# Vision-transformer block with routed experts: query, key and value from two-part rows and weights, bias as three bfloat16 rows, attention and experts in one block

**Profile.** How to read it: one execution, slowest core, us unless ns; L and a number is a source line. 1 busy time by engine, 2 the same in 40 slices (tenths; PEclk the granted TensorE clock), 3 DMA queues, 4 the chain that set the end, 5 groups by cost and what they waited for, 6 DMA issues and landing times. The chain is left out here.

```text
span 1293.5 us, 22968 instructions
## 1 busy us (share of the span) xinstructions
PE 1194.3 (92%) x7336; PEld 1075.4 (83%) x7336; DVE 921.2 (71%) x1346; ACT 529.3 (41%) x1614; POOL 872.8 (67%) x849
## 2 busy tenths in 40 slices
PE   5879999999999999999999987159999999999996
PEld 4668888888888888888888876159999999999995
DVE  2699999999999999999999995134444444444441
ACT  0434445444544454444544442123433343334331
POOL 1166789889898998988889898524444445444542
PEclk9989999999999999999999998669999999999998
DMA  9584020220211202112020000448777777777770
GB/s 293 213 142 165 1 96 24 92 99 14 99 47 68 99 13 99 59 56 99 14 101 14 13 16 14 159 160 264 228 258 250 262 241 256 251 256 245 253 255 11
DMA packets 71998, 171.36 MB, mean 132 GB/s; under 512 B 23727, under 2 KB 45468, under 8 KB 67314
## 3 DMA queue, kind: packets, MB, share of 16 engines
q1 hardware_dynamic: 62034, 150.85, 35.9%
q0 software_dynamic: 9888, 19.54, 4.4%
HBM read 142.42 MB, written 31.68 MB: 135 GB/s over the span
## 5 line engine op out<-in xcount | busy, mean ns | idle before, releaser
L739 POOL TENSOR_TENSOR at_av_prod<-at_weight,at_qv 128x1536 f32<-128x1536 f32 x196 | 438.8, 2259 | 64.2 <-PE at_p_yT L481 63.0
L568 DVE TENSOR_TENSOR at_qk_prod<-at_qv,at_p_k 128x2304 f32<-128x2304 f32 x98 | 250.0, 2551 | 25.6 <-ACT at_qv L540 20.1
L604 DVE TENSOR_REDUCE at_score<-at_qk_prod 128x288 f32<-128x2304 f32 x98 | 249.3, 2544 | 0.1
L926 POOL DMA_INDIRECT out<-experts_y_out,experts_token x108 | 109.6, 1015 | 182.4 <-DVE experts_y_out L973 180.3
L992 ACT ACTIVATE experts_hT<-experts_p_he,w 128x384 f32<-128x384 f32 x216 | 125.7, 582 | 230.8 <-PE experts_p_he L1018 225.0
L426 PE MATMUL at_p_h<-WT,x_sb 128*128 128x196 f32 x1176 | 217.1, 335 | 2.9 <-ACT at_unread L521 2.2
L1031 PE MATMUL experts_p_oe<-w,experts_hT 128*128 128x192 f32 x1296 | 216.6, 326 | 0.0
L481 PE MATMUL at_p_yT<-ident,at_av_prod 128*128 128x128 f32 x1764 | 212.1, 275 | 3.4 <-POOL at_av_prod L739 3.4
L1031 PEld LDWEIGHTS experts_p_oe<-w,experts_hT 128*128 128x128 f32 x1296 | 209.8, 190 | 0.0
L481 PEld LDWEIGHTS at_p_yT<-ident,at_av_prod 128*128 128x128 f32 x1764 | 201.7, 142 | 6.0 <-POOL at_av_prod L739 3.8
L1018 PE MATMUL experts_p_he<-experts_xn_part,w_part 128*128 128x384 f32 x1080 | 200.3, 343 | 1.8 <-DVE experts_xn_part L961 1.8
(11 more groups left out here) (126 smaller groups left out, 1428.5 us busy)
## 6 DMA issues: line engine op xcount, KB each, us to landing
w_part<-w_part SPq DMA_DIRECT2D x36, 1536.0 KB, 6.6
x_sb<-xT SPq DMA_DIRECT2D x84, 448.0 KB, 6.2
w<-w_rows SPq DMA_DIRECT2D x36, 675.0 KB, 3.9
experts_x_in<-rows SPq DMA_DIRECT2D x36, 288.0 KB, 3.3
experts_x_in<-rows SPq DMA_DIRECT2D x36, 103.5 KB, 3.0
w_part<-at_w_high SPq DMA_DIRECT2D x4, 768.0 KB, 4.9
w_part<-w SPq DMA_DIRECT2D x4, 768.0 KB, 6.8
w_rows<-w SPq DMA_DIRECT2D x4, 576.0 KB, 13.8
```

The lines of the kernel that those rows point to most:

```text
L568: nc.vector.tensor_tensor(qk_prod[:].rearrange("p (h k f) -> p h k f", h=HEADS, k=HEADS), q.broadcast_to([128, HEADS, HEADS, DV]), k.broad ...
L604: nc.vector.reduce_sum(score[t.parity][:, t.two * HEADS:(t.two + 1) * HEADS] .rearrange("p h k s -> p (h k s)"), qk_prod[:].rearrange("p ( ...
L739: last = nc.gpsimd.tensor_tensor(piece.rearrange("p (k h d) -> p k h d", k=HEADS, h=h1 - h0), w[:, :, h0:h1].broadcast_to(shape), v.unsque ...
L926: nc.gpsimd.indirect_dma_start(out, bass.IndirectOffsetOnAxis(ap=token[u][:, i:i + 1], axis=0), y_out[u][:, i, :], None, bounds_check=N - ...
```

**Starting point.**

| | before |
|---|---|
| median of 3 runs | 1294.18 us (1293.77 to 1300.01) |
| profiled execution / its span | 1295.7 us / 1293.5 us |
| TensorE matmul busy | 1194.3 us (92%) |
| VectorE busy | 921.2 us (71%) |
| GpSimd busy | 872.8 us (67%) |
| ScalarE busy | 529.3 us (41%) |
| mean granted TensorE clock | 0.97 |

**Task.**

```python
tokens = einsum('npd,hd->nph', patches, W) + b            # 768 -> 192
x = layernorm(h)
q, k, v = split(x @ W_attn.T, 3)                          # q, k: (B, N, 12, 2, 8), v: (B, N, 12, 16)
o1, o2 = softmax(q1 k1^T / sqrt(8)) v, softmax(q2 k2^T / sqrt(8)) v
y = (o1 - lam_full * o2) * (1 - LAMBDA_INIT)
h = h + y @ W_out.T
x = layernorm(h); expert = argmax(softmax(x @ gate_w + gate_b - gate_center))
h = h + (gelu(x @ w1[expert] + b1[expert]) @ w2[expert] + b2[expert])
```

**Change tried.**

- Query, key and value: the normalized row is transposed (128 + 2 x 64 columns, the last 64 features twice), its float32r rounding is kept as upper part, a matmul with minus the identity subtracts that in PSUM, and the remainder is the lower part. The weights are split ahead of the loop. Five float32r products over two halves of 288 columns (ten matmuls) replace two float32 matmuls of 384 and two of 192 columns; all go to one two-bank PSUM tile, so query, key and value of a tile start when VectorE is done with the key of the tile before.
- The patch bias is held as three bfloat16 pieces in rows 0, 32 and 64 of a zeroed tile of 96 rows, one bfloat16 matmul for one float32 matmul.
- TensorE's turn: transposes first, then patches, subtraction, sum over heads, ranks, query/key/value, and the output matmuls last. The row is normalized one step earlier (XN_AT) and the stages from the output on run one step less behind.
- The splits of the third and fourth expert's first weights move from steps 6 and 7 to 10 and 11, and their stores go behind the third group's patch loads.
- `attend` and `experts` share one block; the row loads wait for the scatters themselves, and the weights of the second expert tile are loaded after them, not before.

Of the functions that only move or are indented anew, the diff shows the new lines; the old ones stand in the kernel above.

```diff
+QKV_PIECES = ((0, 0, QKV_HALF), (QKV_HALF, QKV_HALF + KD, D), (QKV_HALF + D, QKV_HALF, KD))
...
+QKV_JOBS = ((0, 0, 0), (1, 0, 0), (0, 0, 1), (0, 1, 2), (1, 1, 2))
...
-                sp.dma_start(c["bias"][:, 0:D], a["tok_b"].unsqueeze(0)).then_inc(loaded, 16)
-                sp.dma_start(c["WqkvT"][:], a["W_attnT"].rearrange("(k p) f -> p k f", k=ND)).then_inc(loaded, 16)
+                sp.dma_start(bias[:, 0:D], a["tok_b"].partition_broadcast(KD)).then_inc(loaded, 16)
+                for dst, src in ((c["Wqkv"][:, 0, :], a["W_attnT"][0:128, :]), (c["Wqkv"][0:KB, 1, :], a["W_attnT"][128:D, :]),
+                                 (c["Wqkv"][KB:128, 1, :], a["W_attnT"][128:D, :])):
+                    sp.dma_start(dst, src).then_inc(c["qkv_loaded"], 16)
...
+                nc.gpsimd.memset(c["bias"][:], 0.0).then_inc(bias_zero, 1)
+                nc.gpsimd.tensor_scalar(c["neg_ident"][:], c["ident"][:], -1.0, None, ALU.mult).then_inc(made, 1)
...
-                nc.vector.tensor_copy(c["bias"][:, D:DG], p_fold[0:1, at:at + E]).then_inc(made, 1)
+                nc.vector.tensor_copy(bias[:, D:DG], p_fold[0:KD, at:at + E]).then_inc(bias_step, 1)
+
+
+                dve.wait_ge(bias_zero, 1)
+                dve.wait_ge(bias_step, 1)
+                nc.vector.tensor_copy(c["bias"][0:1, :], bias[0:1, :]).then_inc(made, 1)
+                nc.vector.tensor_copy(piece[0][:], bias[:]).then_inc(bias_step, 1)
+                dve.wait_ge(bias_step, 2)
+                nc.vector.tensor_tensor(less[0][:], bias[:], piece[0][:], ALU.subtract).then_inc(bias_step, 1)
+                dve.wait_ge(bias_step, 3)
+                nc.vector.tensor_copy(c["bias"][32:33, :], less[0][32:33, :]).then_inc(made, 1)
+                nc.vector.tensor_copy(piece[1][:], less[0][:]).then_inc(bias_step, 1)
+                dve.wait_ge(bias_step, 4)
+                nc.vector.tensor_tensor(less[1][:], less[0][:], piece[1][:], ALU.subtract).then_inc(bias_step, 1)
+                dve.wait_ge(bias_step, 5)
+                nc.vector.tensor_copy(c["bias"][64:65, :], less[1][64:65, :]).then_inc(made, 1)
 
...
-    SPLIT_IN = {4: (0, 1), 6: (2,), 7: (3,)}
+    SPLIT_IN = {4: (0, 1), 10: (2,), 11: (3,)}
     STD_AT = 1
+    XN_AT = 2
     NORM_AT, QKV_AT = 3, 3
     SCORE_AT = 4
     PROB_AT = 6
     AV_AT = 7
     SUM_AT = 8
-    OUT_AT = 9
-    H1_AT = 10
-    GATE_AT = 11
-    CHOICE_AT = 12
-    PLACE_AT = 13
-    SCATTER_AT = 20
+    OUT_AT = 8
+    H1_AT = 9
+    GATE_AT = 10
+    CHOICE_AT = 11
+    PLACE_AT = 12
+    SCATTER_AT = 19
 
     with ExitStack() as ctx:
         def sb(name, shape, dt=F32):
...
-        xn = [sb(f"xn{i}", [128, D]) for i in range(2)]
+        xn = [sb(f"xn{i}", [128, D + KB]) for i in range(2)]
         qv = [sb(f"qv{i}", [128, 2, D]) for i in range(GT)]
         qk_prod = sb("qk_prod", [128, HEADS * HEADS * DV])
+        w_qkv_upper = qk_prod[:, 0:2 * 3 * D].rearrange("p (k f) -> p k f", k=2)
         score = [sb(f"score{i}", [128, 2 * HEADS, HEADS, SUBS]) for i in range(2)]
         prob = [sb(f"prob{i}", [128, 2 * HEADS, HEADS, SUBS]) for i in range(2)]
         weight = sb("weight", [128, 2 * HEADS, HEADS])
         av_prod = [sb(f"av_prod{i}", [128, HEADS * D]) for i in range(2)]
-        xT = sb("xT", [KD, ND, 128])
+        xT = sb("xT", [128, 3, 128], F32R)
+        w_qkv = [sb(f"w_qkv{part}", [128, 2, 3 * D], F32R) for part in range(2)]
...
-        p_xT = ps("p_xT", [KD, ND, 256])
-        p_qv = ps("p_qv", [128, 512])
-        p_k = ps("p_k", [128, 512])
+        p_xT = ps("p_xT", [128, 2, 256])
+        p_qkv = ps("p_qkv", [128, 2, 512])
...
+            def store_part(e):
+                sp.wait_ge(w_low, e + 1)
+                sp.dma_start(dram["w1_part"][e, :, 0], w1_high[e % 2][:]).then_inc(w_stored, 16)
+                sp.dma_start(dram["w1_part"][e, :, 1], c["w1"][e % 2][:]).then_inc(w_stored, 16)
+
+            for e in range(2):
+                store_part(e)
+                sp.wait_ge(w_stored, 32 * (e + 1))
+                load_raw(sp, c, a, e, e + 2)
+            for e in range(E):
+                row = dram["w2"][e]
+                sp.dma_start(row[:, 0:KH * D].rearrange("p (k d) -> p k d", k=KH),
+                             a["w2"][e].rearrange("(k p) d -> p k d", k=KH)).then_inc(w2_stored, 16)
+                sp.dma_start(row[:, KH * D:KH * D + KH], a["b1T"][e]).then_inc(w2_stored, 16)
+                sp.dma_start(row[:, KH * D + KH:W2_ROW], a["b2"][e].partition_broadcast(128)).then_inc(w2_stored, 16)
+            for g in range(2, GROUPS):
+                sp.wait_ge(patch_done, (g - 1) * GT)
+                load_patches(sp, c, a, g % 2, g * GTOK)
+                if g == 2:
+                    for e in range(2, E):
+                        store_part(e)
...
+            expert = expert_of(sp, c, 0)
+            load_part(sp, c, dram, 0, expert)
+            load_w2(sp, c, dram, 0, expert)
+            sp.wait_ge(padded, 16 * (SPARE + E))
...
+        @block.tensor
+        def _(pe):
+            def step(i, u):
+                t = At(i, u, NORM_AT)
+                if t.there:
+                    pe.wait_ge(xn_done, t.tile + 1)
+                    wait(pe, low_copied, 2 * t.tile)
+                    for k in range(2):
+                        mm = nc.tensor.matmul(p_xT[:, 0, k * 128:(k + 1) * 128], xn[t.two][:, k * 128:(k + 1) * 128],
+                                              c["ident"][:], is_transpose=True, start=k == 0, stop=False,
+                                              skip_group_check=True)
+                    mm.then_inc(xt_done, 1)
+                t = At(i, u, PATCH_AT)
+                if t.there:
+                    if t.slot == 0:
+                        pe.wait_ge(x_loaded[t.half], t.i * (16 * KI) + 16 * KI)
+                    wait(pe, mean_done, t.tile)
+                    for k in range(KI):
+                        nc.tensor.matmul(p_h[:, 0:DG], x_sb[t.half][:, k, t.slot * 128:(t.slot + 1) * 128],
+                                         c["WT"][:, k, :], start=k == 0, stop=False)
+                    mm = nc.tensor.matmul(p_h[:, 0:DG], c["one_row"][:], c["bias"][:], start=False, stop=True)
+                    mm.then_inc(patch_done, 1)
+                t = At(i, u, NORM_AT)
+                if t.there:
+
+                    pe.wait_ge(xt_copied, t.tile + 1)
+                    nc.tensor.matmul(p_xT[:, 0, :].rearrange("p (x n) -> p x n", x=2), c["neg_ident"][:], xT[:, 0:3:2, :],
+                                     start=False, stop=True, skip_group_check=True).then_inc(less_xt_done, 1)
+                t = At(i, u, SUM_AT)
+                if t.there:
+
+
+                    pe.wait_ge(av_done, t.tile + 1)
+                    wait(pe, yt_copied, t.tile)
+                    for k, pieces in ((0, HEADS), (1, HEADS // 2)):
+                        for n in range(pieces):
+                            at = (k * HEADS + n) * 128
+                            mm = nc.tensor.matmul(p_yT[:, k, 0:128], av_prod[t.two][:, at:at + 128],
+                                                  c["ident"][:], is_transpose=True,
+                                                  start=n == 0, stop=n == pieces - 1)
+                    mm.then_inc(yt_done, 1)
...
+                t = At(i, u, QKV_AT)
+                if t.there:
+                    if t.tile == 0:
+                        pe.wait_ge(qkv_high, 1)
+                        pe.wait_ge(qkv_low, len(QKV_PIECES))
+                    pe.wait_ge(low_copied, 2 * (t.tile + 1))
+                    wait(pe, qkv_copied, t.tile)
+                    wait(pe, qk_done, t.tile)
+                    for n, (wp, k, xp) in enumerate(QKV_JOBS):
+                        for half in range(2):
+                            mm = nc.tensor.matmul(p_qkv[:, half, 0:QKV_HALF], xT[:, xp, :],
+                                                  w_qkv[wp][:, k, half * QKV_HALF:(half + 1) * QKV_HALF],
+                                                  start=n == 0, stop=n == len(QKV_JOBS) - 1)
+                    mm.then_inc(qkv_done, 1)
+                t = At(i, u, OUT_AT)
+                if t.there:
+                    pe.wait_ge(yt_copied, t.tile + 1)
+                    wait(pe, h1_done, t.tile)
+                    for k in range(2):
+                        mm = nc.tensor.matmul(p_o[:, 0:DG], yT[:, k, :], c["WoT"][:, k, :],
+                                              start=k == 0, stop=k == 1)
+                    mm.then_inc(out_done, 1)
+
+            loop(pe, step)
...
+        @block.scalar
+        def _(act):
+            act.wait_ge(qkv_masked, len(QKV_PIECES))
+            nc.scalar.copy(w_qkv[0][:], w_qkv_upper).then_inc(qkv_high, 1)
+
+            def step(i, u):
+                t = At(i, u, NORM_AT)
+                if t.there:
+                    act.wait_ge(xt_done, t.tile + 1)
+                    wait(act, qkv_done, t.tile)
```

(164 more changed lines are left out.)

851 lines of the change are left out of this document (329 added, 522 removed).

**Outcome.** The edit saved 2.3% of the run time.

The changed kernel takes 1266.05 us (median of 4 runs, 1264.82 to 1267.55); the kernel before took 1295.11 us on the same chips (1293.77 to 1300.01). The ratio is 0.9769, 95% interval 0.9745 to 0.9792: 29 us less. The profiled execution's span is 1262.8 us at a mean granted clock of 0.967 (before 1293.5 us at 0.970), so the clock explains none of it.

A forecast was written before the change was run, and what follows sets the result against it. TensorE was taken to bound the attention until VectorE becomes the limit. Gains of 22 (attention), 7 (between phases) and 1 (lags) less 1 (start) made 29 us, so 1265 us, range 1247 to 1283.

The forecast's parts named there:

- TensorE's cut of 0.85 us a tile: Attention: cheaper query/key/value and bias, less the subtraction, shorten TensorE's turn by some 0.85 us, 77 us over some 90 tiles.
- The gain is capped by VectorE: of its 36 us of idle time 22 come back: Attention, 85 to 770 us: TensorE time taken out counts at most VectorE's 36.1 us idle; 22 us counted.
- VectorE's waits for the ranks, for ScalarE and GpSimd will remain: Attention: VectorE still waits now and then for rank matmuls, ScalarE's copy of values and GpSimd; hence 22 of 36 us.
- 7 us between the phases from one block, 1 us from stages that run one step less behind: Attention to experts: one block with later second-tile weights returns about 7 us; shorter lags return 1 us.
- 1 us at the start, the expert phase as it is: Ahead of the loop, bias pieces and weight split cost about 1 us; the expert phase stays unchanged.
- The rival, a longer loop over ScalarE and TensorE at 1306 us: Attention: row-part chain and shared PSUM tile close a loop 0.2 us longer; about 1306 us; slower given 0.07.
- The 12.7 us that GpSimd idled before the end of the attention's block: Between phases: GpSimd idles 12.69 us after its last scatter; one block with later second-tile weights returns about 7 us.

**Why the prediction was right.**

The forecast was 1265 us, the median is 1266.05 us. The mechanism was right; the hit within 1 us is luck, since errors of 5 to 6 us cancel (below). The main cause of the 29 us: TensorE set the attention's pace (99% busy), lost about 0.8 us of a turn, and VectorE, which had 36 us of idle time in that stretch, took over as the limit. From VectorE's first to its last product of query and key the kernel takes 715.7 us where it took 741.6, 25.9 us less.

- **TensorE's cut of 0.85 us a tile.** Held: query/key/value 1.95 to 1.40 us, plus 0.20 us for the subtraction; bias 0.52 us to under 0.1 us. The prices worked because they came from rows of the same operation: the experts' float32r matmuls of 384 columns, scaled by columns. With the bias pieces in place a float32 patch matmul of 196 columns costs 0.33 us from start to start (1.99 us for six), the bfloat16 one of the same size 0.09 us. The Trainium skill, FP8 and Floating Point Precision, TensorE Precision Notes, says that true FP32 takes four passes through the array; by the ratio of 3.7 the trace agrees, but only roughly: the same bfloat16 matmul took 0.09 us in the kernel with the bias pieces alone and 0.03 us in the changed one.
- **The gain is capped by VectorE: of its 36 us of idle time 22 come back.** Right in kind, 4 us too small; the 22 was a judgement, with no row behind it. With the bias pieces alone the kernel took 1278.86 us, 16 of the 29 us: the pace stretch fell by 17.6 us. With the float32 bias put back into the changed kernel it took 1269.7 us: the same 0.42 us a tile were worth only 4.8 us of the pace stretch there. So the two cuts do not add up; the first one that lets VectorE run earns most. Without VectorE's top-score reduction and subtraction the changed kernel took 1244.1 us, with 130 us less GpSimd work 1260.97 us and an almost unchanged pace: VectorE is the limit now. With less work for VectorE no engine is full (TensorE 94%, VectorE and GpSimd 92%), and the longest waits are for GpSimd.
- **VectorE's waits for the ranks, for ScalarE and GpSimd will remain.** This is where the 4 us were lost in the forecast: VectorE's waits for the rank matmuls fell from 22.0 us to 0.6 us, and from 85 to 720 us the trace names no other wait of VectorE. The 11 us that it idles there are short gaps between its own instructions, which the forecast had named but not counted. The waits for the ranks were not a price of the ranks but the place where VectorE's slack showed. The kernel before with the new order of TensorE's turn alone took 1287.18 us, and 14.7 of 18.8 us of that wait (85 to 720 us) stayed, since TensorE was still full.
- **7 us between the phases from one block, 1 us from stages that run one step less behind.** 6.1 and 4.4 us by the trace. The first is nearly right, and both halves of the edit were needed: one block with the second tile's weights still loaded first took 1269.02 us, and the time from the last scatter to the experts' first transposes went from 22.5 to 21.4 us only, because the rows, loaded earlier, then landed behind the weights. The lags were put too low: with the order and lags alone the drain, from the last product to the end of the last scatter's issue, was shorter by 4.7 us.
- **1 us at the start, the expert phase as it is.** Too small: the start costs 3.1 us, and little of it is the bias. With the bias pieces alone the first loads end at 14.7 us where they ended at 12.9, and the pieces follow, but the first product of query and key comes only 0.3 us later; with the float32 bias back in the changed kernel it comes 0.8 us earlier. By the rows, most of it is a row's longer way: from the first transposes to the first product the changed kernel takes 7.8 us (38.90 to 46.74) where the kernel before took 3.6 (40.00 to 43.64), because the patch matmuls of another tile and the subtraction stand between, in part at a granted clock of 0.50, the lower of its two levels (1.2 of 2.4 GHz), after TensorE had stood still for 2.1 us (43 to 46 us; 1.00 in the kernel before). No run takes this apart. The experts take 442.0 us where they took 439.5. Of these 2.6 us, 1.4 are one wait of TensorE for the eighth tile's normalized rows; the rest was not followed. So 5.7 us of cost against a forecast of 1, and 36.4 us of gain against 30, made a sum that came out right.
- **The rival, a longer loop over ScalarE and TensorE at 1306 us,** did not come: ScalarE went from 333 of 685 to 406 of 655 us, and TensorE's longest regular wait, 26.4 us from 85 to 720 us, is for VectorE to release the key in PSUM, while VectorE is busy 98% of the time.
- **The later splits** of two experts' weights cost VectorE time and returned none that the trace shows: the third expert's took 0.95 and 1.76 us at its old place, where GpSimd stood still, and 2.02 and 3.01 us at its new one, beside GpSimd's products; the fourth's took 2.20 and 3.00 us before and 2.21 and 3.00 us after. That is 2.3 us on the engine that is now the limit.

The 12.7 us that GpSimd idled before the end of the attention's block were its scatter and the block's end, not the weights. In the kernel before the last scatter landed at 835.7 us, 5.1 us after its start, and GpSimd went on at 844.25, 8.6 us later; with the bias pieces alone and with the order alone it was 8.6 us too. The last of the second tile's weights landed 1.8 to 2.8 us after GpSimd had gone on (in the kernel before 13.2 us after their issue at 833.75), the first tile's 2.5 to 3.5 us before. In the changed kernel the rows are loaded 0.8 us after the last scatter has landed. What the 8.6 us consist of stays open.

**What to carry to other kernels.**

Price a cut on the limiting engine by the idle time of the engine behind it, not by the cut: 0.42 us of TensorE a tile were worth 17.6 us as the first cut and 4.8 us as the last one. To find the engine that limits, look for the one without idle time and for waits that changed sides; a share of the chain that ended last is no proof, as GpSimd's 47% show. When a barrier is taken away, look what the freed transfer queues behind: here the first transposes gained 1 us from the single block, and the other 5 us only once the second tile's weights were put after the rows.

**What the runs showed of the hardware.**

Some of VectorE's operations on SBUF alone slow down beside GpSimd's, and the other way round. The kernel before, timeline of VectorE (the splits of the third and fourth expert's weights, the same two operations on the same shapes, and a reduction before and after) and of GpSimd:

```profile
51.76 2.55 DVE L604 TENSOR_REDUCE at_score<-at_qk_prod 128x288 f32<-128x2304 f32 x1
...
55.81 0.95 DVE L555 TENSOR_SCALAR at_w_high<-w 128x1536 int32<-128x1536 int32 x1
56.80 1.76 DVE L558 TENSOR_TENSOR w<-w,at_w_high 128x1536 f32<-128x1536 f32 x1
...
65.65 2.20 DVE L555 TENSOR_SCALAR at_w_high<-w 128x1536 int32<-128x1536 int32 x1
67.88 3.00 DVE L558 TENSOR_TENSOR w<-w,at_w_high 128x1536 f32<-128x1536 f32 x1
...
73.38 2.55 DVE L604 TENSOR_REDUCE at_score<-at_qk_prod 128x288 f32<-128x2304 f32 x1
```

```profile
54.21 0.19 POOL L723 TENSOR_TENSOR at_shift<-at_neg_mean,at_rstd 128x2 f32<-128x2 f32 x1
63.35 0.67 POOL L730 TENSOR_TENSOR at_weight<-at_prob 128x288 f32<-128x288 f32 x1 [8.95 <-DVE at_prob L597]
64.09 5.17 POOL L739 TENSOR_TENSOR at_av_prod<-at_weight,at_qv 128x1536 f32<-128x1536 f32 x2
69.24 1.69 POOL L710 TENSOR_SCALAR at_veps<-at_squares 128x2 f32<-128x2 f32 x1
```

Beside idle GpSimd the pair took 2.7 us, beside its products 5.2 us, and the products took 5.17 us where the next two, from 71.94 us, took 4.46. Beside those next two the reduction, on SBUF alone as well, took 2.55 us, as it did beside a nearly idle GpSimd, so not every operation slows down. VectorE's products of query and key, which read the key from PSUM, took 2.55 us all along. The Trainium skill, SBUF — State Buffer, Terms, says that VectorE and GpSimd share one pair of SBUF ports, exclusively; the rows agree that they contend, and their times fit turns of whole instructions: VectorE's first operation ended at 67.85 us, about its undisturbed 0.95 us after the first of GpSimd's two products (67.03 us), and GpSimd's TENSOR_SCALAR, 0.19 us at 53.16 us, took 1.69 us here and ended at 70.93 us, when VectorE's second operation had ended at 70.88.

- A bfloat16 matmul with 96 rows and 196 columns took 0.03 to 0.09 us of TensorE from start to start where the one-row float32 matmul took 0.52 us.
- Between the landing of the last scatter and the first load of rows lay 9.3 us with a block end (three kernels) and 0.8 to 1.0 us with a plain wait for the scatters; from the end of the scatter's issue it was 13.4 to 14.0 us and 5.0 to 6.5 us.
- The load of 288 KB of rows landed after 3.8 us (median of the three in the stretch) behind one tile's weights and after 9.1 us behind two.
